# A 16-head attention whose scale moves into the queries and whose output projection becomes plain fp32

## The chip, the cores and the metric

The kernel runs on one Trainium2 chip, the same program on all 8 cores, each with 2 of the 16 sequences. The metric is the device time of the slowest core in microseconds (us), as a median over executions.

## The reference

Two decoder layers, normalised after each sublayer, on x of 16 x 128 x 256. Layer 0: differential attention, a long convolution, and a mixture of 8 experts. Layer 1: the attention of this change, a WKV recurrence and a feed-forward with low-rank experts. What the change touches is this (16 heads of 128, weights given as codes and block scales):

```python
q = _mxfp4_matmul(x, wq_codes, wq_scales) + bq      # k and v likewise; codes * scales, then x @ w
scores = jnp.einsum('bqhd,bkhd->bhqk', q, k) / jnp.sqrt(jnp.float32(HEAD_DIM))
attn = jax.nn.softmax(scores, axis=-1)
out = jnp.einsum('bhqk,bkhd->bqhd', attn, v).reshape(B, S, NUM_HEADS * HEAD_DIM)
return _mxfp4_matmul(out, wo_codes, wo_scales) + bo
```

## The kernel before

Each stage is written by hand as one function per engine. Tokens sit on the 128 partitions, 256 tokens (2 sequences) per core. The second attention, `attn1`, is a software pipeline over 16 heads. One step k is `pe(k)`, `act(k)`, `dve(k)` and `pool(k)`, and each engine walks its own list in program order; semaphores join them. The tiles keep their names in the profile with the digit left out: `a1_qkT` is `a_qkT`.

- TensorE (`pe`): scores(k); turn(k-1), the transpose of the softmax; project(k+2), q and k of a head two steps ahead, 12 matmuls at line 85; weigh_values(k-1), line 1387; project_values(k+1), 6 matmuls at line 74; output(k-2), line 1397. An fp32 matrix is split into a high and a low fp32r half, and three products (high x high, high x low, low x high) replace one fp32 product. A plain fp32 matmul shows as two matmul records: four records for two sequences (scores, weigh_values).
- VectorE (`dve`): the row maximum (L1282) and its product with the scale, `a1_shift` (L1285); the copy of the transposed softmax (L1291); codes times scales of the q, k weights four heads ahead (L1138) and of the v weights (L1143); the reciprocal (L1295); codes times scales of the output weights (L1180) and their low half `a1_o_lo` (L1195); the copy of v (L1218); the low half of the head (L1301).
- ScalarE (`act`): high halves of the weights (L1153, L1157), exponentials with the scale as an operand (L1253), the high half of the output weights (L1189), q and k with their bias (L1206), the high half of the head (L1261).
- GpSimd (`pool`): the low half of the q, k weights (L1163), the normalised softmax (L1232), the low half of the v weights (L1171).

The weights arrive on SyncE's queue in the order q/k, v, output weights; each waits for its buffer to be free, which for the output weights is o_multiply of four heads before. Ahead of the attention stands the mixture of experts, whose down projection (line 1008) is a plain fp32 matmul of 128x256, the shape that the output projection also has. Behind the last head `pe_last`, `act_last`, `dve_last` write out the order of the final two steps by hand, and `dve_add` adds the sum to X; sequence 0 is added when its own last matmul is done.

The few lines that the sum leans on:

```python
# output(pe, k): three products for each sequence
terms = ((head_hi, o_hi), (head_hi, o_lo), (head_lo, o_hi))
# order in dve(k)
greatest(k); turned_read(k - 1); w_multiply(k + 4); invert(k); o_multiply(k + 1); o_low(k); values_read(k + 1); head_low(k - 1)
# order in pool(k)
w_low(k + 3); normed(k); wv_low(k + 3)
```

Of the kernel before, what the change touches and what calls it, by code (L numbers as in the profile page):

```python
# [7 lines left out]
F32 = mybir.dt.float32  # L8
F32R = mybir.dt.float32r
BF16 = mybir.dt.bfloat16  # L10
ACT = mybir.ActivationFunctionType
# [3 lines left out]
P = 128  # L15
B_ALL = 16
B = B_ALL // NCORES
T = 128
BT = B * T
D = 256  # L20
# [39 lines left out]
def tokens(b):  # L60

    return slice(b * T, (b + 1) * T)
# [975 lines left out]
def attn1(nc, m, env, inp, ln, s):  # L1038

    X, XTh, XTl, ident, bank = (env[n] for n in ("X", "XTh", "XTl", "ident", "bank"))  # L1040
    SCALE = 1.0 / math.sqrt(DH1)
    N = H1
    RAW, RING = 4, 3
# [4 lines left out]
    o_raw = m.sb("a1_o_raw", [P, RAW, 2, D])  # L1048
    w_bias = m.sb("a1_w_bias", [P, N, 3])
# [4 lines left out]
    wv_full = m.sb("a1_wv_full", [P, DT, V2])  # L1054
    wv_hi = m.sb("a1_wv_hi", [P, 2, DT, V2], F32R)
    wv_lo = m.sb("a1_wv_lo", [P, 2, DT, V2], F32R)
    o_full = m.sb("a1_o_full", [P, 2, D])
    o_hi = m.sb("a1_o_hi", [P, RING, D], F32R)
    o_lo = m.sb("a1_o_lo", [P, RING, D], F32R)
    qkT = m.sb("a1_qkT", [P, 3, 2, BT])  # L1060
    v = m.sb("a1_v", [P, 3, B, V2])
    negmax = m.sb("a1_negmax", [P, 2, B])
    shift = m.sb("a1_shift", [P, 2, B])
    sums = m.sb("a1_sums", [P, 2, B])
    recip = m.sb("a1_recip", [P, 2, B])
    probs = m.sb("a1_probs", [P, 2, B, T])
    normed = m.sb("a1_normed", [P, 2, B, T])
    normedT = m.sb("a1_normedT", [P, 2, BT])
    head_hi = m.sb("a1_head_hi", [P, RING, BT], F32R)
    head_lo = m.sb("a1_head_lo", [P, RING, BT], F32R)  # L1070
    proj_ps = [bank[0], bank[1]]
    v_ps, s_ps, nT_ps, head_ps = bank[2], bank[3], bank[4], bank[5]
    out_ps = [bank[6], bank[7]]
# [4 lines left out]
    bo_done = m.sem("a1_bo_done")  # L1078
# [4 lines left out]
    wvhi_done = m.sem("a1_wvhi_done")  # L1083
    wvlo_done = m.sem("a1_wvlo_done")
    ofull_done = m.sem("a1_ofull_done")
    ohi_done = m.sem("a1_ohi_done")
    olo_done = m.sem("a1_olo_done")
    projected = m.sem("a1_projected")
    proj_read = m.sem("a1_proj_read")
    v_projected = m.sem("a1_v_projected")  # L1090
# [2 lines left out]
    maxed = m.sem("a1_maxed")  # L1093
    exped = m.sem("a1_exped")
# [2 lines left out]
    turned = m.sem("a1_turned")  # L1097
    nT_done = m.sem("a1_nT_done")
    valued = m.sem("a1_valued")
    hi_done = m.sem("a1_hi_done")  # L1100
    lo_done = m.sem("a1_lo_done")
    multiplied = m.sem("a1_multiplied")
    added = m.sem("a1_added")

    def inside(k):
        return 0 <= k < N
# [67 lines left out]
    def o_multiply(dve, h):  # L1174
        if not inside(h):
            return
        dve.wait_ge(o_in[h % RAW], 16 * (h // RAW + 1))
        if h >= 2:
            dve.wait_ge(olo_done, h - 1)
        nc.vector.tensor_tensor(o_full[:, h % 2, :], o_raw[:, h % RAW, 0, :], o_raw[:, h % RAW, 1, :], ALU.mult)\  # L1180
            .then_inc(ofull_done, 1)

    def o_high(act, h):
        if not inside(h):
            return
        act.wait_ge(ofull_done, h + 1)
        if h >= RING:
            act.wait_ge(multiplied, h - RING + 1)
        nc.scalar.activation(o_hi[:, h % RING, :], o_full[:, h % 2, :], ACT.Copy).then_inc(ohi_done, 1)  # L1189

    def o_low(dve, h):
        if not inside(h):
            return
        dve.wait_ge(ohi_done, h + 1)
        nc.vector.tensor_tensor(o_lo[:, h % RING, :], o_full[:, h % 2, :], o_hi[:, h % RING, :].bitcast(F32),  # L1195
                                ALU.subtract).then_inc(olo_done, 1)

    def project_read(act, k):

        if k == 0:  # L1200
            act.wait_ge(const_in, 32)
        act.wait_ge(projected, k + 1)
        if k >= 3:
            act.wait_ge(scored, k - 2)
        for a in range(2):
            nc.scalar.activation(qkT[:, k % 3, a, :], proj_ps[k % 2][:, a * BT:(a + 1) * BT], ACT.Identity,  # L1206
                                 bias=w_bias[:, k, a:a + 1]).then_inc(proj_read, 1)

# [8 lines left out]

    def pool_bias(pool):  # L1220
        pool.wait_ge(const_in, 32)
        for b in range(B):
            pool.wait_ge(ln["turned"], s * B + b + 1)
        nc.gpsimd.tensor_tensor(X[:, :, :], X[:, :, :], bo[:, :].unsqueeze(1).broadcast_to([P, B, D]), ALU.add)\
            .then_inc(bo_done, 1)
# [13 lines left out]
    def scores_of(k):  # L1239
        return proj_ps[N % 2] if k == N - 1 else s_ps  # L1240

    def head_of(k):
        return {N - 2: proj_ps[1 - N % 2], N - 1: v_ps}.get(k, head_ps)
# [2 lines left out]
        return s_ps if k == N - 1 else nT_ps  # L1246

    def exponentials(act, k):
        act.wait_ge(maxed, 2 * k + 2)
        if k >= 2:  # L1250
            act.wait_ge(normed_done, k - 1)
        for b in range(B):
            nc.scalar.activation(probs[:, k % 2, b, :], scores_of(k)[:, b * T:(b + 1) * T], ACT.Exp, scale=SCALE,  # L1253
                                 bias=shift[:, k % 2, b:b + 1], accum_out=sums[:, k % 2, b:b + 1]).then_inc(exped, 1)

    def head_high(act, k):

        act.wait_ge(valued, k + 1)
        if k >= RING:
            act.wait_ge(multiplied, k - RING + 1)  # L1260
        nc.scalar.activation(head_hi[:, k % RING, :], head_of(k)[:, 0:BT], ACT.Identity, bias=w_bias[:, k, 2:3])\  # L1261
            .then_inc(hi_done, 1)

    def act(act, k):
        w_high(act, k + 3)
        exponentials(act, k)
        o_high(act, k)
        project_read(act, k + 2)
        if inside(k - 1):
            head_high(act, k - 1)  # L1270

    def act_last(act):

        for k in range(N - 2, N):
            exponentials(act, k)
            o_high(act, k)
        for k in range(N - 3, N):
            head_high(act, k)

    def greatest(dve, k):  # L1280
        dve.wait_ge(scored, k + 1)
        nc.vector.tensor_reduce(negmax[:, k % 2, :], scores_of(k)[:, 0:BT].rearrange("p (b s) -> p b s", b=B),  # L1282
                                AX_X, ALU.max, negate=True).then_inc(maxed, 1)
        dve.wait_ge(maxed, 2 * k + 1)
        nc.vector.tensor_scalar(shift[:, k % 2, :], negmax[:, k % 2, :], SCALE, None, ALU.mult).then_inc(maxed, 1)  # L1285

    def turned_read(dve, k):
        dve.wait_ge(turned, k + 1)
# [5 lines left out]
        dve.wait_ge(exped, B * (k + 1))  # L1294
        nc.vector.reciprocal(recip[:, k % 2, :], sums[:, k % 2, :]).then_inc(recip_done, 1)  # L1295

    def head_low(dve, k):
        dve.wait_ge(hi_done, k + 1)
        if k >= RING:
            dve.wait_ge(multiplied, k - RING + 1)  # L1300
        nc.vector.scalar_tensor_tensor(head_lo[:, k % RING, :], head_of(k)[:, 0:BT], w_bias[:, k, 2:3],  # L1301
                                       head_hi[:, k % RING, :].bitcast(F32), ALU.add, ALU.subtract).then_inc(lo_done, 1)

    def dve(dve, k):
        greatest(dve, k)
        if inside(k - 1):
            turned_read(dve, k - 1)
        w_multiply(dve, k + 4)
        invert(dve, k)
        o_multiply(dve, k + 1)  # L1310
        o_low(dve, k)
        values_read(dve, k + 1)
        if inside(k - 1):
            head_low(dve, k - 1)

    def dve_last(dve):

        k = N - 2
        greatest(dve, k)
        turned_read(dve, k - 1)  # L1320
        greatest(dve, k + 1)
        invert(dve, k)
        o_multiply(dve, k + 1)
        o_low(dve, k)
        values_read(dve, k + 1)
        invert(dve, k + 1)
        turned_read(dve, k)
        head_low(dve, k - 1)
        turned_read(dve, k + 1)
        head_low(dve, k)  # L1330
        o_low(dve, k + 1)
        head_low(dve, k + 1)

    def project(pe, k):
        pe.wait_ge(wlo_done, k + 1)
# [44 lines left out]
    def weigh_values(pe, k):  # L1380
        pe.wait_ge(nT_done, k + 1)
        pe.wait_ge(v_done, B * (k // 2 + 1))
        if 1 <= k < N - 2:
            pe.wait_ge(lo_done, k)
        pair = slice(k % 2 * DH1, (k % 2 + 1) * DH1)
        for b in range(B):
            last = nc.tensor.matmul(head_of(k)[:, b * T:(b + 1) * T], v[:, k // 2 % 3, b, pair],  # L1387
                                    normedT[:, k % 2, b * T:(b + 1) * T], start=True, stop=True)
        last.then_inc(valued, 1)

    def output(pe, k):
        pe.wait_ge(lo_done, k + 1)
        pe.wait_ge(olo_done, k + 1)
        for b in range(B):
            terms = ((head_hi, o_hi), (head_hi, o_lo), (head_lo, o_hi))
            for at, (hd, o) in enumerate(terms):
                last = nc.tensor.matmul(out_ps[b][:, 0:D], hd[:, k % RING, tokens(b)], o[:, k % RING, :],  # L1397
                                        start=(k == 0 and at == 0), stop=(k == N - 1 and at == 2))

            if b == B - 1 or k == N - 1:  # L1400
                last.then_inc(multiplied, 1)

# [28 lines left out]

    def dve_add(dve, b):
        dve.wait_ge(multiplied, N + b)
        dve.wait_ge(bo_done, 1)
        nc.vector.tensor_tensor(X[:, b, :], X[:, b, :], out_ps[b][:, 0:D], ALU.add).then_inc(added, 1)

    return dict(steps=N - 2, heads=N, act_last=act_last, dve_last=dve_last, pe_last=pe_last, sync_bias=sync_bias,
# [826 lines left out]
```

## Time and profile before

| | us |
|---|---|
| median of 3 runs | 235.13 (234.53 to 235.87) |
| the profiled execution's own time | 236.61 |
| its span, slowest core (core 5) | 234.8 |
| spans of the eight cores | 227.9 to 234.8 |

The time of an execution counts a little around the span: 236.61 - 234.8 = 1.8 us here. A row of the timeline reads: start, length, engine, line, operation, output<-inputs, shapes, count; a bracket tells idle time before it and what ended it. Matmuls are pipelined, so their lengths overlap, and the distance from start to start is what one costs. PEclk is the granted TensorE clock as a share of 2.4 GHz.

### The profile page before, as it was taken

The numbers are of one execution on the slowest core, as the hardware profiler recorded it, in microseconds if no ns is written. First come the engines' busy times: TensorE is split into PE (matmuls) and PEld (weight loads), VectorE is DVE, ScalarE is ACT, GpSimd is POOL, SyncE is SP. The second block draws the span as 40 slices with busy tenths as digits, with TensorE's granted clock in tenths as the row PEclk, the third lists the DMA queues.
The fourth block names the chain that finished last, engine by engine and source line by source line (L and its number), as shares of the span: only waits on it lengthen the run. The fifth ranks groups of instructions, "written<-read, shape, count | busy, mean of one in ns | idle before, by whom it ended". The sixth has DMA issues, their size and how long they took to land.

```text
span 234.8 us, 4103 instructions; the slowest of 8 cores (227.9 to 234.8 us)
## 1 busy us (share of the span) xinstructions
PE 206.7 (88%) x1322; PEld 180.8 (77%) x1322; DVE 175.9 (75%) x421; ACT 108.7 (46%) x359; POOL 121.9 (52%) x129
## 2 busy tenths in 40 slices
PE   7968999989649599999699999999999998769981
PEld 6644765659439499999689989999999997756860
DVE  0696788856898637595568799888878767689774
ACT  2055588755140253362424757757767745132010
POOL 3295366731591579379304475765775642155231
PEclk9995899999877889999988888888888888888885
DMA  5959960000030169847970489897895000000001
GB/s 117 265 150 280 249 234 1 0 3 0 17 119 3 21 201 292 263 105 165 293 238 0 137 257 211 307 217 230 260 231 176 0 0 4 0 0 0 0 3 46
DMA packets 19846, 29.91 MB, mean 127 GB/s; under 512 B 3024, under 2 KB 9456, under 8 KB 19824
## 3 DMA queue, kind: packets, MB, share of 16 engines
q1 hardware_dynamic: 19824, 29.64, 44.1%
q8 instruction: 11, 0.18, 0.3%
q14 instruction: 11, 0.09, 0.1%
HBM read 29.34 MB, written 0.29 MB: 126 GB/s over the span
## 4 chain that ended last, share of the span: by engine, by line
PE 64%; DVE 16%; issue 7%; DMA 5%; POOL 4%; SPq 1%; ACT 1%; POOLq 0%; DVEq 0%
PE scores L85 16%; PE scores L74 5%; PE scores L458 5%; PE bank L317 5%; PE bank L1397 5%; PE bank L1008 4%; PE scores L1368 3%; DMA a_wv_raw<-in_a_wv 3%; PE bank L1387 3%; PE scores L1890 2%; PE bank L751 2%; DMA p_w<-in_a_w 2%; PE scores L450 2%; POOL ln_rstd L164 2%; DVE X L136 2%
## 5 line engine op out<-in xcount | busy, mean ns | idle before, releaser
L390 ACT ACTIVATE a_probs<-scores,a_negmax 128x128 f32<-128x128 f32 x64 | 22.5, 378 | 8.9 <-DVE a_negmax L397 8.9
L1232 POOL TENSOR_TENSOR a_normed<-a_probs,a_recip 128x256 f32<-128x256 f32 x16 | 11.3, 709 | 25.8 <-DVE a_recip L1295 25.8
L164 POOL TENSOR_TENSOR ln_rstd<-ln_var_eps,minus_half 128x1 f32<-128x1 f32 x12 | 7.0, 593 | 33.3 <-DVE ln_var_eps L124 33.3
L1163 POOL TENSOR_TENSOR a_w_lo<-a_w_full,a_w_hi 128x512 fp32r<-128x512 f32 x16 | 20.4, 1272 | 6.8 <-ACT a_w_hi L1153 6.6
L380 POOL TENSOR_TENSOR a_scaled<-a_probs,a_factor 128x1024 f32<-128x1024 f32 x8 | 17.5, 2182 | 11.6 <-DVE a_factor L427 11.6
L851 POOL TENSOR_TENSOR m_w_lo<-m_w_raw,m_w_hi 128x1024 fp32r<-128x1024 f32 x8 | 19.2, 2404 | 5.5 <-ACT m_w_hi L843 5.5
L1253 ACT ACTIVATE a_probs<-scores,a_shift 128x128 f32<-128x128 f32 x32 | 11.5, 363 | 20.9 <-DVE a_shift L1285 20.8
L1890 PE MATMUL scores<-ones 128*128 128x128 f32 x112 | 18.4, 321 | 1.1 <-DVE ones L2032 1.1
L1890 PEld LDWEIGHTS scores<-ones 128*128 128x128 f32 x112 | 17.4, 235 | 1.3 <-DVE ones L2032 1.1
L85 PE MATMUL scores<-XTh,m_w_hi 128*128 128x256 f32 x64 | 14.2, 305 | 2.1 <-DVE m_hid L966 2.1
L317 PEld LDWEIGHTS bank<-p_xT,p_w 128*128 128x128 f32 x80 | 12.7, 244 | 4.0 <-issue 2.3
L317 PE MATMUL bank<-p_xT,p_w 128*128 128x128 f32 x80 | 14.6, 342 | 1.0 <-DMA p_xT<-in_xT 0.6
L85 PE MATMUL scores<-XTh,a_w_hi 128*128 128x256 f32 x64 | 15.4, 327 | 0.0
L1171 POOL TENSOR_TENSOR a_wv_lo<-a_wv_full,a_wv_hi 128x256 fp32r<-128x256 f32 x16 | 14.5, 908 | 0.8 <-ACT a_wv_hi L1157 0.8
L1138 DVE TENSOR_TENSOR a_w_full<-a_w_raw 128x512 f32<-128x512 f32 x16 | 12.7, 791 | 2.8 <-DMA a_w_raw<-in_a_w 2.8
L1206 ACT ACTIVATE a_qkT<-scores,a_w_bias 128x256 f32<-128x256 f32 x32 | 13.4, 472 | 2.5 <-PE scores L85 1.7
L176 ACT ACTIVATE XTh<-bank 128x256 fp32r<-128x256 f32 x6 | 2.3, 385 | 25.6 <-PE bank L170 25.3
L85 PE MATMUL scores<-XTh,a_w_lo 128*128 128x256 f32 x64 | 14.0, 305 | 0.0
L85 PE MATMUL scores<-XTl,a_w_hi 128*128 128x256 f32 x64 | 14.0, 304 | 0.0
L390 ACT ACTIVATION_READ_ACCUMULATOR a_probs<-scores,a_negmax 128x1 f32 x64 | 13.9, 217 | 0.0
L1195 DVE TENSOR_TENSOR a_o_lo<-a_o_full,a_o_hi 128x256 fp32r<-128x256 f32 x16 | 12.9, 808 | 0.0
L458 PE MATMUL scores<-p_kz,p_Q 32*128 32x256 f32 x64 | 12.5, 461 | 0.4
(243 smaller groups left out, 645.7 us busy)
## 6 DMA issues: line engine op xcount, KB each, us to landing
a_w_raw<-in_a_w SPq DMA_DIRECT2D x16, 512.0 KB, 5.8
m_w_raw<-in_m_w SPq DMA_DIRECT2D x8, 512.0 KB, 9.2
a_wv_raw<-in_a_wv SPq DMA_DIRECT2D x8, 512.0 KB, 7.1
a_o_raw<-in_a_wo SPq DMA_DIRECT2D x16, 256.0 KB, 4.6
c_toep<-c_rows_dram SPq DMA_DIRECT2D x1, 2048.0 KB, 10.6
m_w_down<-in_m_down SPq DMA_DIRECT2D x8, 256.0 KB, 5.1
p_w<-in_a_w SPq DMA_DIRECT2D x5, 256.0 KB, 5.6
n_wo<-in_a_wo SPq DMA_DIRECT2D x1, 512.0 KB, 4.4
```

Source lines behind the costliest of these rows:

```text
L85: last = nc.tensor.matmul(out, weights[i](n), x[k](n), start=(i == k == n == 0), stop=(k == 1 and n == tiles - 1))
L317: last = nc.tensor.matmul(proj_ps[i % 2][:, half * T:(half + 1) * T], w[:, dt, c], xT[:, dt, tokens(b)], start=(dt == 0), stop=(dt == DT - 1))
L380: nc.gpsimd.tensor_tensor(scaled[:, u % 2, :, :], probs[:, u % 3, :, :], factor[:, u % 2, :].unsqueeze(2).broadcast_to([P, R, T]), ALU.mult)\
L390: nc.scalar.activation(probs[:, k % 3, r, :], s_all[k % 2][:, r * T:(r + 1) * T], ACT.Exp, bias=negmax[:, k % 2, r:r + 1], accum_out=sums[ ...
L458: nc.tensor.matmul(banks[h][:, i * 2 * T:(i + 1) * 2 * T], Q[c, b, j, :], kz[c, b, :, :].rearrange("p r s -> p (r s)"), start=False, stop= ...
L851: nc.gpsimd.tensor_tensor(w_lo[:, e % RING, :, :], w_raw[:, e % RAW, :, :], w_hi[:, e % RING, :, :].bitcast(F32), ALU.subtract).then_inc(w ...
L1138: nc.vector.tensor_tensor(w_full[:, h % 2, :, :], w_raw[:, h % RAW, :, 0, :], w_raw[:, h % RAW, :, 1, :], ALU.mult)\
L1163: nc.gpsimd.tensor_tensor(w_lo[:, h % RING, :, :], w_full[:, h % 2, :, :], w_hi[:, h % RING, :, :].bitcast(F32), ALU.subtract).then_inc(wl ...
L1171: nc.gpsimd.tensor_tensor(wv_lo[:, c % 2, dt, :], wv_full[:, dt, :], wv_hi[:, c % 2, dt, :].bitcast(F32), ALU.subtract).then_inc(wvlo_done, 1)
L1195: nc.vector.tensor_tensor(o_lo[:, h % RING, :], o_full[:, h % 2, :], o_hi[:, h % RING, :].bitcast(F32), ALU.subtract).then_inc(olo_done, 1)
L1206: nc.scalar.activation(qkT[:, k % 3, a, :], proj_ps[k % 2][:, a * BT:(a + 1) * BT], ACT.Identity, bias=w_bias[:, k, a:a + 1]).then_inc(pro ...
L1890: nc.tensor.matmul(banks[2][:, 0:P], env["ones"][:, :], env["ones"][:, :], start=True, stop=True)
```

## The change

The query copy multiplies by the scale and adds a bias that GpSimd has scaled once beforehand (`q_bias`), so that the row maximum itself, negated, is the shift of the exponentials: the L1285 operation goes. In the output projection the high and low halves of head and weights go (one ScalarE and two VectorE operations per head), and the three fp32r products become one plain fp32 product. `a1_o_full` grows from 2 to 4 buffers, freed by the matmul.

```diff
             act.wait_ge(const_in, 32)
+            act.wait_ge(bo_done, 1)
...
-        for a in range(2):
-            nc.scalar.activation(qkT[:, k % 3, a, :], proj_ps[k % 2][:, a * BT:(a + 1) * BT], ACT.Identity,
-                                 bias=w_bias[:, k, a:a + 1]).then_inc(proj_read, 1)
+        nc.scalar.activation(qkT[:, k % 3, 0, :], proj_ps[k % 2][:, 0:BT], ACT.Identity, scale=SCALE,
+                             bias=q_bias[:, k:k + 1]).then_inc(proj_read, 1)
+        nc.scalar.activation(qkT[:, k % 3, 1, :], proj_ps[k % 2][:, BT:2 * BT], ACT.Identity,
+                             bias=w_bias[:, k, 1:2]).then_inc(proj_read, 1)
...
+        nc.gpsimd.tensor_scalar(q_bias[:, :], w_bias[:, :, 0], SCALE, None, ALU.mult).then_inc(bo_done, 1)
...
-        if h >= 2:
-            dve.wait_ge(olo_done, h - 1)
+        if h >= 4:
+            dve.wait_ge(multiplied, h - 3)
...
-        nc.vector.tensor_scalar(shift[:, k % 2, :], negmax[:, k % 2, :], SCALE, None, ALU.mult).then_inc(maxed, 1)
...
-            nc.scalar.activation(probs[...], scores_of(k)[...], ACT.Exp, scale=SCALE, bias=shift[:, k % 2, b:b + 1], ...)
+            nc.scalar.activation(probs[...], scores_of(k)[...], ACT.Exp, bias=negmax[:, k % 2, b:b + 1], ...)
...
-            terms = ((head_hi, o_hi), (head_hi, o_lo), (head_lo, o_hi))
-            for at, (hd, o) in enumerate(terms):
-                last = nc.tensor.matmul(out_ps[b][:, 0:D], hd[:, k % RING, tokens(b)], o[:, k % RING, :],
-                                        start=(k == 0 and at == 0), stop=(k == N - 1 and at == 2))
+            last = nc.tensor.matmul(out_ps[b][:, 0:D], head[:, k % RING, tokens(b)], o_full[:, k % 4, :],
+                                    start=(k == 0), stop=(k == N - 1))
```

`o_high`, `o_low` and `head_low` go with all their calls, in the steady step and in the hand-written end; `head_high` becomes `head_read` with the same operation and an fp32 output.

## Rows read from the trace of the kernel before

**Rows 1.** Spans and mean granted TensorE clock of two cores
```profile
core 0: 234.2 us, clock 0.942
...
core 5: 234.8 us, clock 0.865
```

**Rows 2.** Steady heads, core 0: us, engines' busy time (instructions), PEclk, DMA share, GB/s
```profile
144.00:193.00 49.00, 47.01 (x384) 44.85 (x385) 46.71 (x113) 34.32 (x116) 32.45 (x47) 1.00 0.62 199
```

**Rows 3.** The same stretch and columns, core 5
```profile
144.00:193.00 49.00, 49.00 (x370) 49.00 (x369) 40.36 (x106) 32.82 (x106) 30.61 (x45) 0.81 0.64 178
```

**Rows 4.** The same stretch and columns, core 6
```profile
144.00:193.00 49.00, 47.66 (x394) 45.68 (x393) 46.62 (x112) 33.01 (x111) 31.82 (x47) 1.00 0.59 184
```

**Rows 5.** Timeline of TensorE, core 0: the scores' starts and one steady step
```profile
133.49 0.60 PE L1368 MATMUL scores<-a_qkT 128*128 128x128 f32 x4
...
151.41 0.61 PE L1368 MATMUL scores<-a_qkT 128*128 128x128 f32 x4
...
155.68 0.61 PE L1368 MATMUL scores<-a_qkT 128*128 128x128 f32 x4
...
157.49 0.39 PE L85 MATMUL scores<-XTl,a_w_hi 128*128 128x256 f32 x2
157.97 0.71 PE L1387 MATMUL bank<-a_normedT,a_v 128*128 128x128 f32 x4
...
159.24 0.27 PE L1397 MATMUL bank<-a_o_hi,a_head_hi 128*128 128x256 f32 x1
...
159.95 0.61 PE L1368 MATMUL scores<-a_qkT 128*128 128x128 f32 x4
...
193.77 1.05 PE L1368 MATMUL scores<-a_qkT 128*128 128x128 f32 x8
```

**Rows 6.** Timeline of VectorE, core 0: a late transfer, then part of a steady step
```profile
145.62 0.43 DVE L1143 TENSOR_TENSOR a_wv_full<-a_wv_raw 128x256 f32<-128x256 f32 x1 [0.69 <-DMA a_wv_raw<-in_a_wv]
...
156.83 0.77 DVE L1285 TENSOR_SCALAR a_shift<-a_negmax 128x2 f32<-128x2 f32 x1
157.51 0.41 DVE L1291 COPY a_normedT<-bank 128x256 f32<-128x256 f32 x1
157.84 0.68 DVE L1138 TENSOR_TENSOR a_w_full<-a_w_raw 128x512 f32<-128x512 f32 x1
...
158.78 0.15 DVE L1295 RECIPROCAL a_recip<-a_sums 128x2 f32<-128x2 f32 x1
...
159.17 0.83 DVE L1195 TENSOR_TENSOR a_o_lo<-a_o_full,a_o_hi 128x256 fp32r<-128x256 f32 x1
```

**Rows 7.** Timeline of GpSimd, core 0, the same step
```profile
156.29 1.28 POOL L1163 TENSOR_TENSOR a_w_lo<-a_w_full,a_w_hi 128x512 fp32r<-128x512 f32 x1
159.01 0.72 POOL L1232 TENSOR_TENSOR a_normed<-a_probs,a_recip 128x256 f32<-128x256 f32 x1 [1.44 <-DVE a_recip L1295]
...
160.55 1.29 POOL L1163 TENSOR_TENSOR a_w_lo<-a_w_full,a_w_hi 128x512 fp32r<-128x512 f32 x1
```

**Rows 8.** Timeline of VectorE in the last steps, core 0 and then core 5
```profile
194.88 0.17 DVE L1285 TENSOR_SCALAR a_shift<-a_negmax 128x2 f32<-128x2 f32 x1
...
199.95 0.41 DVE L1195 TENSOR_TENSOR a_o_lo<-a_o_full,a_o_hi 128x256 fp32r<-128x256 f32 x1
```

**Rows 9.** Chain that ended last, core 5, in order of time: start, length, what
```profile
119.85 2.63 PE bank L1008 x10
...
130.47 0.55 PE scores L1368 x4
...
143.50 0.53 PE scores L1368 x4
...
193.37 1.07 PE scores L1368 x8
```

**Rows 10.** Timeline of TensorE, core 5, experts' down projection at full clock
```profile
90.55 1.03 PE L1008 MATMUL scores<-m_w_down,m_hid 128*128 128x256 f32 x4
91.41 1.03 PE L1008 MATMUL bank<-m_w_down,m_hid 128*128 128x256 f32 x4
```

More of the change, by code:

```diff
@@ L1056, in attn1 @@
     wv_lo = m.sb("a1_wv_lo", [P, 2, DT, V2], F32R)
-    o_full = m.sb("a1_o_full", [P, 2, D])
-    o_hi = m.sb("a1_o_hi", [P, RING, D], F32R)
-    o_lo = m.sb("a1_o_lo", [P, RING, D], F32R)
+    o_full = m.sb("a1_o_full", [P, 4, D])
     qkT = m.sb("a1_qkT", [P, 3, 2, BT])
@@ L1062, in attn1 @@
     negmax = m.sb("a1_negmax", [P, 2, B])
-    shift = m.sb("a1_shift", [P, 2, B])
+    q_bias = m.sb("a1_q_bias", [P, N])
     sums = m.sb("a1_sums", [P, 2, B])
@@ L1068, in attn1 @@
     normedT = m.sb("a1_normedT", [P, 2, BT])
-    head_hi = m.sb("a1_head_hi", [P, RING, BT], F32R)
-    head_lo = m.sb("a1_head_lo", [P, RING, BT], F32R)
+    head = m.sb("a1_head", [P, RING, BT])
     proj_ps = [bank[0], bank[1]]
@@ L1085, in attn1 @@
     ofull_done = m.sem("a1_ofull_done")
-    ohi_done = m.sem("a1_ohi_done")
-    olo_done = m.sem("a1_olo_done")
     projected = m.sem("a1_projected")
@@ L1099, in attn1 @@
     valued = m.sem("a1_valued")
-    hi_done = m.sem("a1_hi_done")
-    lo_done = m.sem("a1_lo_done")
+    head_done = m.sem("a1_head_done")
     multiplied = m.sem("a1_multiplied")
@@ L1177, in o_multiply @@
         dve.wait_ge(o_in[h % RAW], 16 * (h // RAW + 1))
-        if h >= 2:
-            dve.wait_ge(olo_done, h - 1)
-        nc.vector.tensor_tensor(o_full[:, h % 2, :], o_raw[:, h % RAW, 0, :], o_raw[:, h % RAW, 1, :], ALU.mult)\
+        if h >= 4:
+            dve.wait_ge(multiplied, h - 3)
+        nc.vector.tensor_tensor(o_full[:, h % 4, :], o_raw[:, h % RAW, 0, :], o_raw[:, h % RAW, 1, :], ALU.mult)\
             .then_inc(ofull_done, 1)
[L1183 to L1196, printed above, removed]
     def project_read(act, k):
@@ L1248, in exponentials @@
     def exponentials(act, k):
-        act.wait_ge(maxed, 2 * k + 2)
+        act.wait_ge(maxed, k + 1)
         if k >= 2:
@@ L1252, in exponentials, with head_read @@
         for b in range(B):
-            nc.scalar.activation(probs[:, k % 2, b, :], scores_of(k)[:, b * T:(b + 1) * T], ACT.Exp, scale=SCALE,
-                                 bias=shift[:, k % 2, b:b + 1], accum_out=sums[:, k % 2, b:b + 1]).then_inc(exped, 1)
-    def head_high(act, k):
+            nc.scalar.activation(probs[:, k % 2, b, :], scores_of(k)[:, b * T:(b + 1) * T], ACT.Exp,
+                                 bias=negmax[:, k % 2, b:b + 1], accum_out=sums[:, k % 2, b:b + 1]).then_inc(exped, 1)
+    def head_read(act, k):
         act.wait_ge(valued, k + 1)
@@ L1260, in head_high @@
             act.wait_ge(multiplied, k - RING + 1)
-        nc.scalar.activation(head_hi[:, k % RING, :], head_of(k)[:, 0:BT], ACT.Identity, bias=w_bias[:, k, 2:3])\
-            .then_inc(hi_done, 1)
+        nc.scalar.activation(head[:, k % RING, :], head_of(k)[:, 0:BT], ACT.Identity, bias=w_bias[:, k, 2:3])\
+            .then_inc(head_done, 1)
     def act(act, k):
@@ L1266, in act @@
         exponentials(act, k)
-        o_high(act, k)
         project_read(act, k + 2)
         if inside(k - 1):
-            head_high(act, k - 1)
+            head_read(act, k - 1)
     def act_last(act):
@@ L1275, in act_last @@
             exponentials(act, k)
-            o_high(act, k)
         for k in range(N - 3, N):
-            head_high(act, k)
+            head_read(act, k)
     def greatest(dve, k):
@@ L1283, in greatest @@
                                 AX_X, ALU.max, negate=True).then_inc(maxed, 1)
-        dve.wait_ge(maxed, 2 * k + 1)
-        nc.vector.tensor_scalar(shift[:, k % 2, :], negmax[:, k % 2, :], SCALE, None, ALU.mult).then_inc(maxed, 1)
     def turned_read(dve, k):
@@ L1295, in invert @@
         nc.vector.reciprocal(recip[:, k % 2, :], sums[:, k % 2, :]).then_inc(recip_done, 1)
[L1297 to L1302, printed above, removed]
     def dve(dve, k):
@@ L1310, in dve @@
         o_multiply(dve, k + 1)
-        o_low(dve, k)
         values_read(dve, k + 1)
-        if inside(k - 1):
-            head_low(dve, k - 1)
     def dve_last(dve):
@@ L1323, in dve_last @@
         o_multiply(dve, k + 1)
-        o_low(dve, k)
         values_read(dve, k + 1)
@@ L1327, in dve_last @@
         turned_read(dve, k)
-        head_low(dve, k - 1)
         turned_read(dve, k + 1)
-        head_low(dve, k)
-        o_low(dve, k + 1)
-        head_low(dve, k + 1)
     def project(pe, k):
@@ L1383, in weigh_values @@
         if 1 <= k < N - 2:
-            pe.wait_ge(lo_done, k)
+            pe.wait_ge(head_done, k)
         pair = slice(k % 2 * DH1, (k % 2 + 1) * DH1)
@@ L1391, in output @@
     def output(pe, k):
-        pe.wait_ge(lo_done, k + 1)
-        pe.wait_ge(olo_done, k + 1)
+        pe.wait_ge(head_done, k + 1)
+        pe.wait_ge(ofull_done, k + 1)
         for b in range(B):
-            terms = ((head_hi, o_hi), (head_hi, o_lo), (head_lo, o_hi))
-            for at, (hd, o) in enumerate(terms):
-                last = nc.tensor.matmul(out_ps[b][:, 0:D], hd[:, k % RING, tokens(b)], o[:, k % RING, :],
-                                        start=(k == 0 and at == 0), stop=(k == N - 1 and at == 2))
+            last = nc.tensor.matmul(out_ps[b][:, 0:D], head[:, k % RING, tokens(b)], o_full[:, k % 4, :],
+                                    start=(k == 0), stop=(k == N - 1))
             if b == B - 1 or k == N - 1:
@@ L1433, in dve_add @@
         dve.wait_ge(multiplied, N + b)
-        dve.wait_ge(bo_done, 1)
+        dve.wait_ge(bo_done, 2)
         nc.vector.tensor_tensor(X[:, b, :], X[:, b, :], out_ps[b][:, 0:D], ALU.add).then_inc(added, 1)
```

## The prediction

> **What bounds the kernel now.** I read the spans and clocks of all cores first, because the time is that of the slowest. Two cores end within 0.6 us of each other for different reasons. Core 5 ends last at 234.8 us with a low mean clock, core 0 at 234.2 us with a high one [rows 1]. The steady stretch of the attention tells them apart: on core 5 TensorE is busy for all of the 49 us at a granted clock of 0.81, VectorE for 40 [rows 3]. On core 0 the clock is 1.00, TensorE has 2 us to spare and VectorE is busy for 46.7 of 49 [rows 2]. So there are two bounds in one kernel: TensorE where the clock is 0.81, VectorE with GpSimd where it is 1.00.
>
> *Core 5, by the chain of waits.* From the scores of one early head to those of the last pair, 11 steps, the chain takes 193.37 - 143.50 = 49.87 us, 4.53 a step [rows 9], on TensorE alone. A step holds 34 matmul records (4 scores, 2 transposes, 12, 4, 6 and 6 of the output), so one costs 4.53 / 34 = 0.133 us.
>
> *Core 0, by the timelines.* A step takes 159.95 - 155.68 = 4.27 us. TensorE's first part runs from 155.68 to about 157.72 (157.49 plus some 0.23 for its last pair), 18 records at 0.113 each, then it stops until 157.97, 0.25 us, and goes on to 159.95; the six records of the output take 159.95 - 159.24 = 0.71, 0.118 each [rows 5]. What goes round in 4.27 us? GpSimd's three operations take 160.55 - 159.01 + 1.29 = 2.83 us from the start of the normalised softmax to the end of the low half [rows 7]. VectorE's shift on 2 columns lasts 0.77 [rows 6], and 0.17 in the last steps, where the program has no low halves left for GpSimd [rows 8]. It starts at 156.83 and is over at about the time GpSimd's low half is: 156.29 + 1.28 = 157.57. I read it as held back by GpSimd. Behind it come the copy (start 157.51), the q, k weights, the v weights, the reciprocal (start 158.78), and then GpSimd again at 159.01. The ring is 2.83 on GpSimd plus 1.44 from the end of its low half (157.57) to its next softmax product (159.01), 4.27 in sum. The low half of the output weights (0.83, against 0.41 in the last steps) stands beside this ring, in the time that the shift waits away.
>
> **The change, part by part.**
>
> *The shift goes.* The maximum and the copy read PSUM and show no stall in any row, so the copy (157.84 - 157.51 = 0.33 from start to start) moves under GpSimd's operation. The next VectorE operation that reads only SBUF, the q, k weights at L1138, inherits the stall. The ring becomes 4.27 - 0.33 = 3.94 us, provided TensorE allows it.
>
> *Two VectorE operations and one ScalarE operation go* (low half of the output weights, low half of the head, high half of the output weights). On VectorE at least 0.83 a step; beside the ring, so worth nothing in a full-clock step by itself. It also takes work from the end of the last head.
>
> *The query copy with scale, one bias scaled on GpSimd.* Same number of copies. The new GpSimd operation stands ahead of the bias addition, while TensorE still has 24 projection matmuls to do before ScalarE needs it: 24 x 0.113 = 2.7 us of cover. Uncovered it would cost one short operation, under 0.6 us, once. I take nothing.
>
> *The output projection.* Six fp32r records become four fp32 records of 128x256. The experts' down projection has that very shape. At full clock four cost 91.41 - 90.55 = 0.86 us [rows 10]; at the lower clock ten cost 2.63, so four cost 1.05 [rows 9]. Against 0.71 and 6 x 0.133 = 0.80, TensorE gets 0.15 us more a head at full clock and 0.25 more at 0.81.
>
> *The wait that is added.* Output weights are freed by the matmul, three heads back, instead of by the low half. VectorE reaches it a whole step late for it to bind, so nothing; if it did, SyncE's queue behind it would ask for the next weights later.
>
> *Sum at full clock (core 0).* TensorE's step without its pause is 4.27 - 0.25 = 4.02; plus 0.15 is 4.17, above the ring's 3.94. So TensorE becomes the bound and a step gains 4.27 - 4.17 = 0.10, or 0.07 by the mean of the ten last steps, (193.77 - 151.41) / 10 = 4.24 [rows 5]. Ten steps: -0.8 us. The first four steps take 151.41 - 133.49 = 17.92 us [rows 5], 4.48 each, with one v weights transfer late, landing at 145.62 [rows 6]. It was asked for when the output weights of an early head were multiplied, and that moment hardly moves, so about 145.6 stays. Gains ahead of it are lost; behind it, the step that VectorE then drags by its low halves gets back what they take, about 1.1 us (bounds 0, if the landing sets all, and 4 x 0.48 = 1.9, if all four become 4.0). At the end the two low halves and the shift leave the path to the last softmax, -0.6 us or so, and the last sequence-0 sum waits for 10 records at 0.215 instead of 15 at 0.118, +0.4: I take -0.4. Sum: -0.8 - 1.1 - 0.4 = -2.3 us, core 0 at 231.9.
>
> *Sum at 0.81 (core 5).* Eleven steps at +0.25: +2.8 us. The first three steps, 143.50 - 130.47 = 13.03 us [rows 9], hold idle time: their 22 + 28 + 34 records at 0.133 are 11.2. The projection of the output needs 0.25 more once, and stalls behind GpSimd remain: I take 12.2, -0.8. The end: -0.6 for the shorter path, +0.6 for 10 records at 0.263 instead of 15 at 0.133; 0. Sum +2.0, core 5 at 236.8.
>
> **Which of the two counts.** In this trace core 5 is 0.6 us behind core 0, and the change pushes them apart by 4.3 us. If no late core stands at 0.81, core 0 decides: 2.3 less. If one does, as here, it is 2.0 more. The trace shows core 6, with the same program and 47.7 of 49 us of TensorE, at 1.00 [rows 4]: the fall to 0.81 is no consequence of the load alone, which on the full-clock cores is nearly that of core 5. I read it as something an execution has on some cores and not on others, and forecast the executions without it. The own time of the profiled execution, 236.61, is 1.5 above the median of 235.13, which speaks mildly for the shown one being no typical one. Against the median: 235.1 - 2.3 = 232.8; against its own time, with core 0 as the last, 236.6 - 234.8 + 231.9 = 233.7, which is 232.2 after the 1.5. I take **232.7 us**.
>
> A rule of the Trainium skill speaks against this change (TensorE: Matmul & The Clock Gate, "What's actually happening" and the notes behind it, the peak-current limiter): once three cores of a die run dense matmuls, the whole die falls to 13/16 of its clock and stays there while the load lasts. 13/16 is the 0.81 of core 5; that the whole die falls together does not agree with core 6 at 1.00 in the same stage. By the rule every core would take the +0.25 a step, the third rival below.
>
> **The rivals.**
>
> *1. The slowest core stands at 0.81, as core 5 does (30%).* For it: [rows 3], one of the two last cores here. Each output then costs 0.25 more and the ring's gain is worth nothing, since TensorE never waited. Price +2.0 us: 237.1. Slower. It decides from the point at which a core at 0.81 starts its heads late enough to pass core 0, which core 5 does by 4.9 us.
>
> *2. Nothing comes through (15%).* The stall only changes its owner and takes more than I think: the ring with 0.33 put back is 4.27 again, or late transfers hold the early heads as they hold one at 145.62. Then core 0 keeps its steps, the end gives up to 0.4: 234.7 to 235.1. Against it: the copy reads PSUM and has no stall of its own in any row.
>
> *3. TensorE, now without its pause of 0.25 us a step, draws also the late cores down (8%).* Core 0, which starts 3.0 us after core 5 (133.49 against 130.47), would run ten steps at 4.53 + 0.25 = 4.78 instead of 4.24, +5.4, less the 1.1 early: +4.3, less what core 5 led by, 0.6: +3.7, 238.8. Against it: 47 of 49 us busy did not do it before.
>
> **How the numbers follow.** Forecast 47%, rivals 30, 15 and 8. About 0.5%, 1.2 us, is what a measurement here can tell. Faster by more: the forecast, 47, and 3 of the second rival's executions with partial gains: 0.50. Within: most of the second rival and the low edge of the first: 0.15. Slower: 0.35. The range: the forecast's own goes from 231.2 (early steps give all of 1.9, own-time reckoning) to 233.9. The first rival must be in: up to 237.4. So 231.2 to 237.4 leaves out the third rival and little else.
>
> **What would show each step.** The page: no L1285, four records of an fp32 output per head, about 0.215 us apart at clock 1.00 and 0.263 at 0.81. On full-clock cores a step of 4.15 to 4.2 us with TensorE busy throughout, VectorE idle for over a third of it, and the stall on L1138 instead of the shift. On a core at 0.81 a step of 4.78. A TensorE pause that remains in the steady step would say that the ring is another one than mine; a step under 4.1 at full clock, that the fp32 output is cheaper than the experts' rows say. What would make the prediction wrong above all is the clock of the late cores.

## The result, and the profile after

The changed kernel takes 232.91 us as the median of 22 runs (230.24 to 235.66), the kernel before 234.85 us (233.44 to 237.38) in 22 runs. The ratio is 0.9883, 95% interval 0.9854 to 0.9912: 1.2% faster. 232.7 us was forecast. Disturbed runs are left out of the ratio, though not of these medians.

Spans and clocks after, the same view as [rows 1]:

```profile
core 0: 226.6 us, clock 0.941
...
core 2: 230.3 us, clock 0.931
...
core 5: 228.3 us, clock 0.942
```

No core is at 0.81 in the steady heads. The last core, core 2, starts its heads late, at 132.55 us, and runs them at full clock, as core 0 did before. Twenty steady microseconds of core 0 after, the columns of [rows 2]:

```profile
165.00:185.00 20.00, 20.00 (x160) 19.48 (x159) 10.97 (x32) 13.07 (x43) 13.88 (x29) 1.00 0.45 143
```

TensorE is busy in all 20 us at a clock of 1.00, VectorE in 11. Before, the same core had TensorE at 47 of 49 and VectorE at 46.7 [rows 2]. One step of TensorE, which answers to [rows 5]:

```profile
162.47 0.61 PE L1331 MATMUL scores<-a_qkT 128*128 128x128 f32 x4
...
164.52 0.60 PE L1350 MATMUL bank<-a_normedT,a_v 128*128 128x128 f32 x4
164.88 0.48 PE L74 MATMUL scores<-a_wv_hi,XTh 128*128 128x256 f32 x2
...
165.67 1.03 PE L1358 MATMUL bank<-a_o_full,a_head 128*128 128x256 f32 x4
166.53 0.61 PE L1331 MATMUL scores<-a_qkT 128*128 128x128 f32 x4
```

The step is 166.53 - 162.47 = 4.06 us, where it was 4.27. The fp32 output takes 166.53 - 165.67 = 0.86 us, as priced. Before weigh_values (164.52) there is no pause. VectorE and GpSimd in that step, which answer to [rows 6, 7]:

```profile
163.46 0.41 DVE L1269 COPY a_normedT<-bank 128x256 f32<-128x256 f32 x1
163.79 0.68 DVE L1132 TENSOR_TENSOR a_w_full<-a_w_raw 128x512 f32<-128x512 f32 x1
...
164.73 0.16 DVE L1273 RECIPROCAL a_recip<-a_sums 128x2 f32<-128x2 f32 x1
```

```profile
162.46 1.28 POOL L1157 TENSOR_TENSOR a_w_lo<-a_w_full,a_w_hi 128x512 fp32r<-128x512 f32 x1
164.96 0.72 POOL L1214 TENSOR_TENSOR a_normed<-a_probs,a_recip 128x256 f32<-128x256 f32 x1 [1.22 <-DVE a_recip L1273]
165.64 0.73 POOL L1165 TENSOR_TENSOR a_wv_lo<-a_wv_full,a_wv_hi 128x256 fp32r<-128x256 f32 x1
166.52 1.28 POOL L1157 TENSOR_TENSOR a_w_lo<-a_w_full,a_w_hi 128x512 fp32r<-128x512 f32 x1
```

The copy now starts under GpSimd's low half (162.46 to 163.74). The q, k weights start behind it, at 163.79, and take 0.68 us as before: the stall that the prediction put on them does not come here. (It does where TensorE leaves the step to 3.91: 1.08 us on core 1 of `scale_order`.) GpSimd waits 0.15 us between its last two operations, so the ring no longer sets the step. And the low half of the v weights lasts 0.73 us, where it was 0.91. That was not foreseen.

Not every step is 4.06. On core 0 one takes 5.80, on core 7 one 5.31, on core 5 three are over 4.4. The waits of core 0 in 144 to 186 us say why (who waited, for whom: sum in us, times, longest):

```profile
...
DVE a_wv_full L1137 <- DMA a_wv_raw<-in_a_wv: 2.3, 1, 2.3
PEld bank L1340 <- POOL a_normed L1214: 1.7, 1, 1.7
PE bank L1340 <- POOL a_normed L1214: 1.5, 1, 1.5
...
DVE a_w_full L1132 <- DMA a_w_raw<-in_a_w: 0.4, 1, 0.4
```

Late v weights stop VectorE, then the reciprocal, GpSimd's softmax and TensorE's transpose stand behind them.

### The profile page after: what moved, and what is told of

It is laid out like the page before. It is cut to its first block, busy times and chain, and to the rows that moved or that the text cites. A ratio compares the mean times of both kernels' runs of the same rounds, so it can differ in the third digit from the quotient of the medians.

```text
span 230.3 us, 3945 instructions; the slowest of 8 cores (219.8 to 230.3 us)
## 1 busy us (share of the span) xinstructions
PE 196.5 (85%) x1287; PEld 170.5 (74%) x1290; DVE 158.6 (69%) x373; ACT 104.3 (45%) x343; POOL 120.2 (52%) x130
## 4 chain that ended last, share of the span: by engine, by line
PE 56%; DVE 16%; issue 9%; POOL 8%; DMA 8%; SPq 1%; ACT 1%; POOLq 0%; DVEq 0%
PE scores L85 14%; PE scores L458 5%; PE bank L1008 4%; PE bank L317 4%; PE bank L1358 4%; PE scores L74 3%; DMA a_wv_raw<-in_a_wv 3%; PE bank L751 3%; POOL ln_rstd L164 3%; DMA p_row_mask<-in_row_mask 2%; DMA a_w_raw<-in_a_w 2%; POOL a_normed L1214 2%; DVE X L136 2%; PE scores L450 2%; DVE a_w_full L1132 2%
## 5 line engine op out<-in xcount | busy, mean ns | idle before, releaser
L390 ACT ACTIVATE a_probs<-scores,a_negmax 128x128 f32<-128x128 f32 x64 | 22.5, 377 | 8.5 <-DVE a_negmax L397 8.5
L1132 DVE TENSOR_TENSOR a_w_full<-a_w_raw 128x512 f32<-128x512 f32 x16 | 17.1, 1067 | 6.4 <-DMA a_w_raw<-in_a_w 6.4
L1235 ACT ACTIVATE a_probs<-scores,a_negmax 128x128 f32<-128x128 f32 x32 | 11.5, 363 | 12.8 <-DVE a_negmax L1262 12.7
L1850 PE MATMUL scores<-ones 128*128 128x128 f32 x112 | 16.0, 292 | 1.1 <-DVE ones L1992 1.1
L1358 PE MATMUL bank<-a_o_full,a_head 128*128 128x256 f32 x64 | 16.1, 379 | 0.0
L1850 PEld LDWEIGHTS scores<-ones 128*128 128x128 f32 x112 | 15.1, 207 | 1.3 <-DVE ones L1992 1.1
L892 ACT ACTIVATE m_act_g<-scores 128x256 f32<-128x256 f32 x16 | 6.1, 382 | 17.8 <-PE scores L85 17.6
L85 PE MATMUL scores<-XTl,m_w_hi 128*128 128x256 f32 x64 | 13.7, 299 | 0.0
L85 PEld LDWEIGHTS scores<-XTh,m_w_hi 128*128 128x128 f32 x64 | 11.2, 210 | 3.3 <-issue 3.0
L85 PE MATMUL scores<-XTh,m_w_lo 128*128 128x256 f32 x64 | 13.6, 296 | 0.0
L966 DVE TENSOR_TENSOR m_hid<-m_act_g,scores 128x256 f32<-128x256 f32 x16 | 6.4, 415 | 10.3 <-ACT m_act_g L892 10.2
```

Source lines behind the costliest of these rows:

```text
L85: last = nc.tensor.matmul(out, weights[i](n), x[k](n), start=(i == k == n == 0), stop=(k == 1 and n == tiles - 1))
L390: nc.scalar.activation(probs[:, k % 3, r, :], s_all[k % 2][:, r * T:(r + 1) * T], ACT.Exp, bias=negmax[:, k % 2, r:r + 1], accum_out=sums[ ...
L1132: nc.vector.tensor_tensor(w_full[:, h % 2, :, :], w_raw[:, h % RAW, :, 0, :], w_raw[:, h % RAW, :, 1, :], ALU.mult)\
L1358: last = nc.tensor.matmul(out_ps[b][:, 0:D], head[:, k % RING, tokens(b)], o_full[:, k % 4, :], start=(k == 0), stop=(k == N - 1))
L1850: nc.tensor.matmul(banks[2][:, 0:P], env["ones"][:, :], env["ones"][:, :], start=True, stop=True)
```

## The experiments

In all of them the stage is measured alike: the steady step is the distance between the scores' starts of neighbouring heads at full clock, the stage runs from the first scores to the first addition to X. Twelve runs were made in three groups, each group beside the kernel before on one chip. Only ratios within a group compare closely. The medians of the kernel before were 237.0, 237.9 and 237.7 us in groups 1, 2 and 3.

| kernel | step, us | stage, us, per core | ratio to before (95%) | group |
|---|---|---|---|---|
| scale_only | 3.91 to 3.96 | 62.5 to 68.3 | 0.978 (0.973 to 0.983) | 1 |
| proj_only | 4.08 | 66.2 to 67.4 | 0.992 (0.989 to 0.996) | 1 |
| spare_sbuf | 4.08 to 4.10 | 64.7 to 66.1 | 0.993 (0.989 to 0.997) | 1 |
| spare_psum | 4.06 to 4.09 | 64.0 to 68.2 | 0.988 (0.984 to 0.992) | 1 |
| after_again | 4.06 | 63.8 to 65.1 | 0.989 (0.982 to 0.996) | 2 |
| scale_again | 3.91 to 3.96 | 62.5 to 64.9 | 0.989 (0.978 to 0.999) | 2 |
| after_order | 4.06 | 63.8 | 0.984 (0.975 to 0.992) | 2 |
| scale_order | 3.91 to 3.96 | 62.5 to 63.0 | 0.985 (0.972 to 0.997) | 2 |
| before_again | 4.27 | 67.5 to 70.0 | | 3 |
| after_third | 4.06 | 63.8 to 65.8 | 0.981 (0.974 to 0.987) | 3 |
| after_order_again | 4.06 | 63.8 | 0.970 (0.965 to 0.975) | 3 |
| scale_order_again | 3.91 to 3.96 | 62.5 to 63.0 | 0.970 (0.965 to 0.975) | 3 |

### The two halves by themselves

`scale_only` is the kernel before with the scale in the queries, by the lines shown under "The change". The three fp32r products stay:

```diff
...
-        dve.wait_ge(maxed, 2 * k + 1)
-        nc.vector.tensor_scalar(shift[:, k % 2, :], negmax[:, k % 2, :], SCALE, None, ALU.mult).then_inc(maxed, 1)
```

> Only the scale moves into the queries; the output projection stays three fp32r products with its split halves. Theory (the shift held VectorE back behind GpSimd, the ring was 4.27 us): the steady step at full clock falls to 3.9 to 4.0 us (ring 3.94, TensorE 4.06 - 0.15 = 3.91), so this half alone brings as much as or more than the whole change, some 2 to 4 us. Rival (VectorE was bound by its amount of work, above all the two low halves that stay here): the step stays above 4.15 us and the time within 1 us of before.

The step is 3.91 or 3.96 us on all cores where no weights are late. The theory holds, and the rival falls: both low halves are still VectorE's work, and it does not bind. In time this half alone is 2.2% below before in this group, about 5 us where 2 to 4 were expected, and 1.1% in group 2. Core 1, VectorE, one step:

```profile
169.38 0.42 DVE L1285 TENSOR_REDUCE a_negmax<-scores 128x2 f32<-128x256 f32 x1 [0.35 <-PE scores L1369]
169.73 0.41 DVE L1292 COPY a_normedT<-bank 128x256 f32<-128x256 f32 x1
...
171.39 0.83 DVE L1195 TENSOR_TENSOR a_o_lo<-a_o_full,a_o_hi 128x256 fp32r<-128x256 f32 x1
```

VectorE now waits 0.35 us for TensorE in each step.

`proj_only` is the changed kernel with the shift back (the lines above put in again, exponentials and query copy as before):

> Only the output projection becomes plain fp32; the shift on VectorE stays. Theory: the ring through the shift stays, the steady step at full clock stays 4.2 to 4.3 us with a TensorE pause of 0.2 us, the shift still lasts 0.7 us or more, the time gains at most 1 us, at the two ends of the stage. Rival (the two low halves were the bound): the step falls to 4.06 us as in the whole change and the gain is nearly all there.

This was a miss. The step is 4.08 us, not 4.2 to 4.3, TensorE has no pause of 0.2 us in it, and the time is 0.8% below before, 1.8 us, where at most 1 was expected. Yet it is not the rival's case either: TensorE alone would take 4.06, and the shift is still there and held. Core 0, VectorE and then GpSimd:

```profile
176.56 0.54 DVE L1263 TENSOR_SCALAR a_shift<-a_negmax 128x2 f32<-128x2 f32 x1
177.01 0.41 DVE L1269 COPY a_normedT<-bank 128x256 f32<-128x256 f32 x1
```

```profile
174.42 0.71 POOL L1212 TENSOR_TENSOR a_normed<-a_probs,a_recip 128x256 f32<-128x256 f32 x1 [1.49 <-DVE a_recip L1273]
175.10 0.73 POOL L1165 TENSOR_TENSOR a_wv_lo<-a_wv_full,a_wv_hi 128x256 fp32r<-128x256 f32 x1
175.79 1.28 POOL L1157 TENSOR_TENSOR a_w_lo<-a_w_full,a_w_hi 128x512 fp32r<-128x512 f32 x1
```

The shift ends at 177.10, GpSimd's low half at 177.07. The ring stands, but its GpSimd part has become shorter: from 174.42 to 177.07 it is 2.65 us, where it was 2.83 [rows 7]. With the 1.44 of VectorE's part that is 4.09, a hair above TensorE's 4.06. The difference is one operation, the low half of the v weights. Its mean in 144 to 186 us on core 0, in `scale_only` (912 ns; the kernel before has the same) and in `proj_only` (count | busy us, mean ns | idle before):

```profile
L1171 POOL TENSOR_TENSOR a_wv_lo<-a_wv_full,a_wv_hi 128x256 fp32r<-128x256 f32 x10 | 9.1, 912 | 0.0
```

```profile
L1165 POOL TENSOR_TENSOR a_wv_lo<-a_wv_full,a_wv_hi 128x256 fp32r<-128x256 f32 x10 | 7.3, 725 | 0.0
```

It takes 0.91 us where VectorE makes the low half of the output weights, 0.73 where it does not. In the step before, that VectorE operation runs from 159.17 to about 160.00 [rows 6] across the end of GpSimd's softmax at 159.73 [rows 7]. I read it as held behind one GpSimd operation and holding up the next. The two kernels show that the 0.19 us goes with the halves of the output projection; that it is this one operation of them is read from the overlap and was not tested by itself. So 4.27 - 0.19 = 4.08.

### Is it the operation, the wait, or the place it reads from?

Both kernels are the changed one with one more product behind the maximum, whose result nobody uses.

```diff
...
+        nc.vector.tensor_scalar(spare[:, k % 2, :], negmax[:, k % 2, :], SCALE, None, ALU.mult).then_inc(spare_done, 1)
```

> The changed kernel plus one VectorE product per head on two columns of the maximum, SBUF to SBUF, written to a tile nobody reads. Theory (such an operation is held until GpSimd's operation ends): it lasts 0.6 us or more in the steady step at full clock, the copy behind it starts that much later, and the step goes from 4.06 to 4.2 to 4.3 us although TensorE and ScalarE wait for nothing new. Rival (what cost time before was the exponentials' wait for the shift): it lasts under 0.2 us, the step stays 4.06 us.

```diff
+        nc.vector.tensor_scalar(spare[:, k % 2, :], scores_of(k)[:, 0:B], SCALE, None, ALU.mult).then_inc(spare_done, 1)
...
-        act.wait_ge(maxed, k + 1)
+        act.wait_ge(spare_done, k + 1)
...
+            pe.wait_ge(spare_done, k)
```

> The changed kernel plus one VectorE product per head on two columns of the scores in PSUM, for which the exponentials wait, as they did for the shift. Its result is not used. Theory (only operations that read SBUF alone are held behind GpSimd): it lasts under 0.2 us beside the same GpSimd operation, the step stays within 0.05 us of 4.06. Rival (the wait itself costs): the step rises to 4.2 us or more, as with the product from SBUF.

All 16 instances of each (least, median, most in ns, slowest core), from SBUF and then from PSUM:

```profile
L1269 DVE TENSOR_SCALAR a_spare<-a_negmax x16: 169/482/1143, 135.7 to 194.9; 128x2 f32<-128x2 f32 x16
```

```profile
L1269 DVE TENSOR_SCALAR a_spare<-scores x16: 159/160/163, 134.6 to 195.4; 128x2 f32<-128x2 f32 x16
```

From SBUF it is held for up to 1.14 us, from PSUM never, with the wait of the exponentials in place. The wait costs nothing that can be seen: the step is 4.06 on seven cores and 4.09 on core 6, where TensorE has no pause either. From SBUF the settled step is 4.08 to 4.10 where no weights are late, as in `proj_only`. The settled step is not the whole price. On core 5 of `spare_sbuf`, where no weights are late, the product is held for 0.85 us in the fourth step, which takes 4.45, and the stage takes 64.7 us; on core 3 of `spare_psum`, with none late either, it takes 64.0. The direction was as the theory said. The two sizes were not (0.48 us for 0.6 or more, 4.09 for 4.2 to 4.3), for the same reason as above: the ring is 0.19 shorter once the low half of the output weights is gone.

### The late weights

SyncE's queue asks for q and k weights, v weights, output weights, head by head. The output weights wait for a buffer that comes free at o_multiply of four heads before, late, and everything behind stands in the queue. `after_order` lets the output weights follow two heads later:

```diff
+        if h < 4:
+            sync_output(sp, h)
+        elif h >= 6:
+            sync_output(sp, h - 2)
+        if h == N - 1:
+            sync_output(sp, N - 2)
+            sync_output(sp, N - 1)
+
+    def sync_output(sp, h):
         if h >= RAW:
             sp.wait_ge(ofull_done, h - RAW + 1)
...
```

The wait and the transfer of the output weights, which stood at the end of the queue's list for head h, become this function.

`scale_order` is `scale_only` with the same edit.

> The changed kernel itself, as the one to compare the other three with: 0.985 to 0.992 of before, steady step 4.06 us at full clock.

> The changed kernel with another order on SyncE's queue: the output weights of a head are asked for two heads later, so the q, k and v weights no longer stand behind a buffer that comes free late. Theory (the steps of 4.5 to 5.8 us that remain are late weights, asked for too late): no step behind the fourth head over 4.2 us on most cores, the stage 1 to 2 us shorter on the slowest core, 1 to 2 us faster than the changed kernel. Rival (the memory is short of bandwidth in this stage, whatever the order): as many late steps as before, time within 0.5 us.

> Scale only, on one chip with the changed kernel. Theory (behind the scale TensorE is the bound, and the fp32 output costs it 0.15 us a head): 3.91 against 4.06 us a step, 1.5 to 2.5 us faster than the changed kernel. Rival (the earlier difference was the chip's): within 0.5 us of it.

> Scale only, with the same new order of the weights. Theory: the two gains add up, step 3.91 us without late steps, 3 us or more faster than the changed kernel. Rival (bandwidth): steps at 3.91 ask for the weights 4% faster than 4.06, late steps come back, and it is no faster than scale only.

In `after_order` no step from the fourth on is longer than 4.07 us on any of the eight cores, and every stage takes 63.8 us. The weights of q and k, in 144 to 186 us: the slowest core after, then the slowest core of `after_order`.

```profile
L1132 DVE TENSOR_TENSOR a_w_full<-a_w_raw 128x512 f32<-128x512 f32 x9 | 8.8, 974 | 2.9 <-DMA a_w_raw<-in_a_w 2.9
```

```profile
L1141 DVE TENSOR_TENSOR a_w_full<-a_w_raw 128x512 f32<-128x512 f32 x9 | 6.6, 733 | 0.0
```

The bandwidth rival falls: the same bytes at the same pace, without one wait. The late steps were a matter of when the transfers are asked for. In time, though, group 2 leaves the four kernels within each other's intervals. `after_order` was expected 1 to 2 us and `scale_order` 3 us or more ahead of `after_again`; the medians give 0.4 and 1.9, and the ratio of `scale_order` rests on one execution. `scale_again` was expected 1.5 to 2.5 us ahead of `after_again` and is level: its cores keep a step of 3.91 or 3.96 but lose up to 2.1 us to late weights, perhaps because each step wants them sooner. Its stages average 63.9 against 64.6 us. The third group repeats the two orders:

> The kernel before, profiled once more. If the granted clock of 0.81 belongs to single executions, all or most cores stand at 1.00 here in the attention and step in 4.27 us. If it belongs to this kernel's load on cores 4 and 5, they stand at 0.81 again with 4.53.

> The changed kernel again, the measure for the next two on this chip: step 4.06 us, stage 63.8 to 66 us from the first scores to the addition, with late weights on most cores.

> The changed kernel with the output weights asked for two heads later. Theory: no late step on any core, the stage 63.8 us on all, about 1 us faster than the changed kernel at the median. Rival (the late transfers only move to another place): same time within 0.3%.

> Scale in the queries, three fp32r products kept, weights in the new order. Theory: no late step, stage 62.5 us, 2 to 2.5 us faster than the changed kernel, the fastest of all. Rival: the time is set by the start of the stage, which varies by several us, and the three cannot be told apart.

No step is late again in either order. The medians are 234.76 us for the changed kernel, 231.52 with the new order, 230.82 with the new order and the scale alone. Both versions with the new order beat both kernels by their medians: 3.0% below before, 1.0 points below the changed kernel in the same group, where the intervals (0.965 to 0.975 and 0.974 to 0.987) touch at their ends. About 1 us was expected of the order. The direction came, and the stages are shorter by up to 2.0 us; the size in time is not settled by so few executions. Between the two orders the ratios are level, though the stage is 0.8 to 1.3 us shorter in the one. So `scale_order_again` met its rival in that part: the first scores start anywhere from 124.8 to 133.4 us there, and that spread hides the last microsecond.

`before_again` has all cores at a clock of 1.00 in the attention, 4.27 us a step on cores 4 and 5 too. So the 0.81 of [rows 3] is not what this load brings on cores 4 and 5 each time. It is not the only execution of its kind either, as the next section shows.

## Why the prediction was right, and where it was not

**Which case comes true: right.** It rested on reading 0.81 as a property of single executions and not of the load. The mean clocks of all executions bear this out. In 21 of the 163 that have clocks on record, over the kernels of this case, some cores have a mean between 0.79 and 0.88 over the span, as cores 4 and 5 had in the first profile (0.87); in the rest no core is below 0.90. The low cores always come in neighbouring pairs (0 and 1, 2 and 3, 4 and 5, 6 and 7), and any pair can be it. The kernel before shows it in 8 of 53 executions, the changed kernel in 2 of 34. None of the 22 behind the median of 232.91 us is among them; the two that are, measured later, took 237.93 and 241.13 us. So the first rival (30%) does occur, in single executions and not at the median; its price of 2.0 us has no trace of the changed kernel to check it. The third (8%) did not occur in any trace: in the thirteen other profiles, with TensorE up to 100% busy, the lowest mean of a core between 140 and 185 us is 0.96.

The rule of the Trainium skill on the peak-current limiter (TensorE: Matmul & The Clock Gate, "Seeing it yourself") has a whole die at 13/16 under such a load. No trace here shows a whole die there in the heads, with all eight cores dense: the one trace with 0.81 has cores 4 and 5 there and cores 6 and 7 of the same die at 1.00. Of the 21 executions, three without a trace have all four cores of a die low, at means from 0.79 to 0.88.

**The ring through the shift: right in kind, shown.** The operation is held while GpSimd works, it costs nothing that can be seen if it reads PSUM, and the step is 3.91 once it is gone and the output is left alone. The ring was put at 3.94; at 3.91 TensorE hides it, so it is no longer than that. In the changed kernel TensorE's 4.06 lies above it.

**"Beside the ring, so worth nothing in a full-clock step by itself": wrong.** This is the step that failed, on the low half of the output weights. `proj_only` shows it worth 0.19 us, 4.27 to 4.08, through GpSimd's operation behind it. I had seen that VectorE waits for GpSimd and not asked the reverse. It left the sum untouched only because TensorE bounds the whole change.

**TensorE's step: 4.17 forecast, 4.06 measured.** The added 0.15 for the fp32 output is right (0.86 against 0.71). The base of 4.02 was too large: behind its pause, TensorE took 158.44 - 157.97 = 0.47 us for the four records of weigh_values. After the change they take 164.88 - 164.52 = 0.36. So the late softmax cost the pause of 0.25 and another 0.11, and a steady step gained 0.21, not 0.10. The 0.11 does not come from the pause itself, as `proj_only` shows, core 0, weight loads (PEld) and matmuls:

```profile
177.48 0.52 PEld L1350 LDWEIGHTS bank<-a_normedT,a_v 128*128 128x128 f32 x4
...
177.50 0.69 PE L1350 MATMUL bank<-a_normedT,a_v 128*128 128x128 f32 x4
177.95 0.48 PE L74 MATMUL scores<-a_wv_hi,XTh 128*128 128x256 f32 x2
```

TensorE does not stop there (its pair before starts at 177.27), yet the four records take 177.95 - 177.50 = 0.45. VectorE's copy ends at 177.42, so the load of its result starts only with the matmul. In the changed kernel the copy ends at 163.87 and the load goes ahead of the matmul by 0.11:

```profile
164.41 0.53 PEld L1350 LDWEIGHTS bank<-a_normedT,a_v 128*128 128x128 f32 x4
```

The prediction also said that a step under 4.1 would mean a cheaper fp32 output. The step came under 4.1 with the output at exactly its price, so that sign would have misled.

**The first four steps: 1.1 us forecast, 2.4 measured.** Core 0, on which the sum was made, took 17.92 us for them before [rows 5] and 2.51 + 4.39 + 4.57 + 4.06 = 15.53 after. That is outside the stated 0 to 1.9, because the late transfer that was thought to stay moved: no v weights are late in the first four steps after. Core 2, which had none late there before either, went from 149.87 - 132.75 = 17.12 to 2.52 + 4.36 + 4.51 + 4.06 = 15.45, 1.7 less.

**The end: 0.4 forecast.** From the last pair's scores to the addition 8.0 us before and 7.7 after: 0.3. The forecast's own two terms, -0.6 and +0.4, add up to -0.2 and not to the -0.4 that was taken.

**Late transfers: half right.** They were thought to take back gains early, and one at 145.62 did before. After the change they came in the middle heads: on core 0 VectorE waits 2.3 us for v weights until 149.30, which makes the step of 5.80. Its last ten steps take 186.84 - 144.50 = 42.34 us, against 193.77 - 151.41 = 42.36 before, so nothing was gained there in sum, where 0.8 was forecast. Together core 0's stage became 68.3 - 65.6 = 2.7 us shorter, near the 2.3 of the sum. That is partly luck: the first steps gave 1.3 us more than forecast, and the last ten gave 0.8 less. Without any late weights, the stage goes from 67.5 us (half of the cores of `before_again`) to 63.8, 3.7 less. With those that come, the eight cores average 64.9 after against 68.1 in `before_again`: 3.2 less. So the sum of 2.3 us was made of terms too small (steady and early steps) and a loss not counted (about 1 us of late weights on the mean core). The time moved by 1.9 us in the medians and by 2.7 by the ratio, around the forecast from both sides. I can't split the rest, since the stage's start varies by several us.

**The net of two halves.** What a full-clock core gained in the steady heads is the scale's: 4.27 to 3.91. The fp32 output then gave 0.15 back, to 4.06. The change moved one bound away and took part of the room with the other hand. This is shown for the steps and the stage; in the time of a whole execution the two versions with the new order are level, at 0.970.

## What to carry to other kernels

When two engines seem busy side by side, follow one ring around and look for short operations that last far too long: they show who holds whom, and the holding may go both ways. Price a removed operation also by what runs behind it on the other engine. Replacing three fp32r products by one fp32 product took 0.15 us more a head here, on the engine that became the bound. When an input comes late, look at the records behind it as well as at the pause: a weight load that can't go ahead made them 0.1 us longer here. Before you take a low clock in one profile for a property of the kernel, or for a single case, look at the clocks of all executions. In a queue of transfers, don't put one that waits for a late buffer ahead of those whose buffers are long free.

## What the runs showed of the hardware

A VectorE product on 128x2 elements took 0.16 us in all 16 cases of a core when it read PSUM, and 0.17 to 1.14 us when it read SBUF while GpSimd worked. In the other direction a GpSimd subtraction on 128x256 went from 0.73 to 0.91 us where a VectorE operation on SBUF had lasted up to its start. A plain fp32 matmul of 128x256 cost two records of 0.215 us at full clock, three fp32r ones 0.35 us together: 0.43 against 0.35. Low mean clocks (0.79 to 0.88) came in 21 of 163 executions, each time on neighbouring pairs of cores, and in one trace cores 4 and 5 stood at 0.81 in the heads while cores 6 and 7 stood at 1.00.
